# Attention on one core: one of eight groups multiplies its probabilities in one fp32 product, and TensorE's order within a batch is new

### What does this kernel compute?

```python
qh = (q @ Wq.T).reshape(N, S_, HEADS, HEAD_DIM).transpose(0, 2, 1, 3)      # HEADS 32, HEAD_DIM 8
kh = (k @ Wk.T).reshape(N, S_, GROUPS, HEAD_DIM).transpose(0, 2, 1, 3)     # GROUPS 8
vh = (v @ Wv.T).reshape(N, S_, GROUPS, HEAD_DIM).transpose(0, 2, 1, 3)
kh = jnp.repeat(kh, GROUP_HEADS, axis=1)
vh = jnp.repeat(vh, GROUP_HEADS, axis=1)
score = jnp.einsum('bhqd,bhkd->bhqk', qh, kh) / math.sqrt(HEAD_DIM)
attn = jax.nn.softmax(score, axis=-1)
out = jnp.einsum('bhqk,bhkd->bhqd', attn, vh)
out = out.transpose(0, 2, 1, 3).reshape(N, S_, EMBED)
return out @ Wfc.T + bfc
```

### Which lines change?

One of the eight groups (the second of pair 3) is no longer cut: its fp32 probabilities are multiplied with fp32 values (padded with zeros to the width of the three parts) in one product per head. So `phi`, `plo`, the fp16 exponential and the subtraction have half the width for pair 3. TensorE's order of a batch is new, the transposition of the output comes one batch later in the program (behind the first transposed score), and ScalarE copies the transposed output behind the first pair of a batch in place of the last pair of the one before. In the last batch VectorE's residual stands behind the normalisation. The order of `dve_batch` is as it was.

```diff
--- before.py
+++ after.py
@@ -62,6 +62,7 @@
 QR = 2
 VW = 32
 GR = 3
+WHOLE = 3
 ZERO_BY_POOL = 2
 
 
@@ -78,6 +79,10 @@
     out_t = out.rearrange("(b p) d -> p b d", p=P)
     ctx_t = ctxT.rearrange("(k p) t -> p k t", p=P)
 
+    def cut_of(p):
+
+        return GH * S if p == WHOLE else 2 * GH * S
+
     def weight_view(w):
         return w.rearrange("(k p) n -> p k n", p=P)
 
@@ -124,8 +129,10 @@
             qs = [sb(f"qs{i}", [P, QCOLS], f32r, att) for i in range(STACKS)]
             ks = [sb(f"ks{i}", [P, QUADS, HALVES, S], f32r, att) for i in range(STACKS)]
             p32 = [sb(f"p32_{i}", [P, 2 * GH * S], f32, att) for i in range(PR)]
-            phi = [sb(f"phi_{i}", [P, 2 * GH * S], f16, att) for i in range(PR)]
-            plo = [sb(f"plo_{i}", [P, 2 * GH * S], f16, att) for i in range(PR)]
+            phi = [sb(f"phi_{i}", [P, cut_of(i)], f16, att) for i in range(PR)]
+            plo = [sb(f"plo_{i}", [P, cut_of(i)], f16, att) for i in range(PR)]
+
+            V32 = sb("V32", [P, NB, VW], f32, att)
             mx = [sb(f"mx{i}", [P, QUADS, HALVES, GH], f32, att) for i in range(STACKS)]
             mrow = [sb(f"mrow{i}", [HEADS, P], f32r, att) for i in range(STACKS)]
             rden = sb("rden", [P, HEADS // 2], f32, att)
@@ -554,11 +561,12 @@
                     n, r = PAIRS * b + p, p
                     act.wait_ge(st_psum, n + 1)
                     wait(act, pv_done, n - PR + 1)
-                    act.activation(phi[r][:], psST[p % 2][:], ACT.Exp, scale=SCALE).then_inc(phi_made, 1)
+                    cut = cut_of(p)
+                    act.activation(phi[r][:, 0:cut], psST[p % 2][:, 0:cut], ACT.Exp, scale=SCALE).then_inc(phi_made, 1)
                     wait(act, plo_made, n - PR + 1)
                     act.activation(p32[r][:], psST[p % 2][:], ACT.Exp, scale=SCALE).then_inc(p32_made, 1)
-                    if p == 3 and exists(b - 1) and not last(b):
-                        act_oT(b - 1)
+                    if p == 0 and exists(b - 2):
+                        act_oT(b - 2)
 
             batches(act, act_batch, peeled=2)
 
@@ -750,7 +758,7 @@
                     n, r = PAIRS * b + p, p
                     pool.wait_ge(p32_made, n + 1)
                     wait(pool, pv_done, n - PR + 1)
-                    pool.tensor_tensor(plo[r][:], p32[r][:], phi[r][:], ALU.subtract).then_inc(plo_made, 1)
+                    pool.tensor_tensor(plo[r][:, 0:cut_of(p)], p32[r][:, 0:cut_of(p)], phi[r][:, 0:cut_of(p)], ALU.subtract).then_inc(plo_made, 1)
 
             batches(pool, pool_batch)
 
@@ -840,6 +848,8 @@
 
 
             dve.memset(V3[:, :, :, 3 * HD:3 * HD + 1], 1.0)
+            steps.link(dve.memset(V32[:, :, 0:3 * HD], 0.0))
+            dve.memset(V32[:, :, 3 * HD:3 * HD + 1], 1.0)
             dve.memset(warm[:], 1.0).then_inc(warm_made, 1)
             for slot in range(ZERO_BY_POOL, STACKS):
                 dve.memset(ks[slot][:].bitcast(f32), 0.0)
@@ -873,6 +883,7 @@
                 dve.wait_ge(v_psum, c + 1)
                 vps = psV[:, 0:CT, :].rearrange("p t (g d) -> p t g d", g=GROUPS)
                 part = [V3[:, c * CT:(c + 1) * CT, :, HD * i:HD * (i + 1)] for i in range(3)]
+                dve.tensor_copy(V32[:, c * CT:(c + 1) * CT, 0:HD], vps[:, :, 2 * WHOLE + 1, :])
                 steps.link(dve.tensor_copy(part[0], vps))
                 steps.link(dve.tensor_tensor(vres[:], vps, part[0], ALU.subtract))
                 steps.link(dve.tensor_copy(part[1], vres[:]))
@@ -954,17 +965,18 @@
             def last_batch():
 
                 combine(NB - 2, 0)
-                residual(NB - 3)
                 make_rsqrt(slice(0, HT))
                 dve.wait_ge(rsqrt_made, 1)
                 norm_x2(0)
+                residual(NB - 3)
                 combine(NB - 2, 1)
                 x1_stats(NB - 3)
 
             def last_plo(p):
                 dve.wait_ge(p32_made, PAIRS * (NB - 1) + p + 1)
                 dve.wait_ge(pv_done, PAIRS * (NB - 2) + p + 1)
-                dve.tensor_tensor(plo[p][:], p32[p][:], phi[p][:], ALU.subtract).then_inc(last_plo_made, 1)
+                cut = cut_of(p)
+                dve.tensor_tensor(plo[p][:, 0:cut], p32[p][:, 0:cut], phi[p][:, 0:cut], ALU.subtract).then_inc(last_plo_made, 1)
 
             def dve_batch(b, slot, turn):
                 if last(b):
@@ -1370,6 +1382,10 @@
                     g = 2 * p + i // GH
                     v = V3[:, bass.ds(b, 1), g, 0:3 * HD + 1].rearrange("p b d -> p (b d)")
                     to = psO[:, (p % 2) * 2 * GH + i, 0:3 * HD + 1]
+                    if i * S >= cut_of(p):
+                        ins = mm(to, p32[r][:, i * S:(i + 1) * S],
+                                 V32[:, bass.ds(b, 1), 0:3 * HD + 1].rearrange("p b d -> p (b d)"), start=True, stop=True)
+                        continue
                     mm(to, phi[r][:, i * S:(i + 1) * S], v, start=True, stop=False)
                     ins = mm(to, plo[r][:, i * S:(i + 1) * S], v, start=False, stop=True)
                 ins.then_inc(pv_done, 1)
@@ -1392,11 +1408,12 @@
 
                 b, slot, turn = NB - 1, (NB - 1) % STACKS, (NB - 1) // STACKS
                 scores_T(b, 0, slot, turn)
+                transpose_O(b - 2)
                 scores_T(b, 1, slot, turn)
                 values(b - 1, 1)
-                project(b - 2)
                 values(b - 1, 2)
                 scores_T(b, 2, slot, turn)
+                project(b - 2)
                 values(b - 1, 3)
                 scores_T(b, 3, slot, turn)
 
@@ -1405,37 +1422,37 @@
                     return last_batch()
                 one_on, two_on = slot_after(slot, turn, 1), slot_after(slot, turn, 2)
                 scores_T(b, 0, slot, turn)
+                if exists(b - 2):
+                    transpose_O(b - 2)
                 if exists(b + 1):
+                    scores(b + 1, 2, *one_on)
                     scores(b + 1, 3, *one_on)
+                scores_T(b, 1, slot, turn)
                 if exists(b - 1):
                     values(b - 1, 1)
+                if exists(b + 1):
+                    scores(b + 1, 4, *one_on)
+                    scores(b + 1, 5, *one_on)
+                if exists(b - 1):
+                    values(b - 1, 2)
+                scores_T(b, 2, slot, turn)
+                if exists(b + 1):
+                    scores(b + 1, 6, *one_on)
                 if exists(b - 2):
                     project(b - 2)
                 if exists(b + 1):
-                    scores(b + 1, 4, *one_on)
-                    scores(b + 1, 5, *one_on)
-                scores_T(b, 1, slot, turn)
-                if exists(b - 1):
-                    values(b - 1, 2)
-                if exists(b + 1):
-                    scores(b + 1, 6, *one_on)
                     scores(b + 1, 7, *one_on)
-                scores_T(b, 2, slot, turn)
                 if exists(b - 1):
                     values(b - 1, 3)
+                scores_T(b, 3, slot, turn)
                 if exists(b + 1):
                     maxima_T(b + 1, one_on[0])
-                scores_T(b, 3, slot, turn)
                 if exists(b + 2):
                     scores(b + 2, 0, *two_on)
                     scores(b + 2, 1, *two_on)
                 values(b, 0)
-                if exists(b - 1):
-                    transpose_O(b - 1)
-                if exists(b + 2):
-                    scores(b + 2, 2, *two_on)
-
-            for g in range(3):
+
+            for g in range(2):
                 scores(1, g, 1, 0)
 
             pe.wait_ge(xT_made, NC)
```

### Where does the old version spend its time?

How to read it: one execution, slowest core, us unless ns; L and a number is a source line. 1 busy time by engine, 2 the same in 40 slices (tenths; PEclk the granted TensorE clock), 3 DMA queues, 4 the chain that set the end, 5 groups by cost and what they waited for, 6 DMA issues and landing times.

```text
span 459.8 us, 10427 instructions
## 1 busy us (share of the span) xinstructions
PE 404.6 (88%) x3180; PEld 328.8 (72%) x3180; DVE 357.8 (78%) x812; ACT 288.1 (63%) x459; POOL 282.8 (62%) x225
## 2 busy tenths in 40 slices
PE   2999878988999899878979989999999999989952
PEld 1655345666666566557868779999999999968841
DVE  7789967999999999988696987677555778736664
ACT  1767168988988988993372466666666666653210
POOL 8303529999999999940677777740006666037772
PEclk9999857999999999976887999999999999999986
DMA  8886444545435444251635377986567888463342
GB/s 274 307 278 244 143 169 144 152 127 177 148 119 166 147 135 143 93 182 41 228 143 164 139 230 230 295 272 193 180 202 235 267 290 274 150 200 98 102 139 91
DMA packets 74759, 84.04 MB, mean 183 GB/s; under 512 B 7136, under 2 KB 64352, under 8 KB 74720
## 3 DMA queue, kind: packets, MB, share of 16 engines
q1 hardware_dynamic: 67280, 63.87, 43.0%
q0 software_dynamic: 6624, 19.15, 13.0%
q10 hardware_dynamic: 816, 0.52, 0.4%
HBM read 39.99 MB, written 41.68 MB: 178 GB/s over the span
## 4 chain that ended last, share of the span: by engine, by line
PE 42%; DVE 23%; issue 11%; POOL 9%; DMA 8%; SPq 3%; ACT 3%; DVEq 1%; POOLq 0%; ACTq 0%
PE psU L1590 10%; POOL gat L775 9%; DVE mx L828 7%; PE psYB L1612 5%; DMA gat<-sorted_y,idx 4%; PE psS L1274 3%; PE psX L1568 3%; PE psST L1355 3%; DVE osum L934 3%; PE psH L1496 2%; PE psG L1496 2%; PE psY L1476 2%; DVE xres L1219 2%; PE psGT L1602 2%; PE psK L1286 2%
## 5 line engine op out<-in xcount | busy, mean ns | idle before, releaser
L753 POOL TENSOR_TENSOR plo<-p,phi 128x1024 f16<-128x1024 f32 x61 | 129.8, 2148 | 18.9 <-ACT p L559 18.0
L775 POOL DMA_INDIRECT gat<-sorted_y,idx x64 | 63.7, 996 | 82.0 <-DMA sorted_y<-yb 58.6
L764 POOL DMA_INDIRECT sorted_x<-xn,idx x64 | 65.9, 1029 | 39.4 <-DVE idx L1091 20.2
L828 DVE TENSOR_REDUCE mx<-psS 128x4 f32<-128x512 f32 x128 | 83.4, 683 | 7.1 <-PE psS L1274 7.0
L557 ACT ACTIVATE phi<-psST 128x1024 f16<-128x1024 f32 x64 | 65.8, 1027 | 18.5 <-PE psST L1355 17.8
L1590 PE MATMUL psU<-Wex,xbhi 128*128 x376 | 69.8, 283 | 1.7 <-DVE xblo L1195 1.7
L559 ACT ACTIVATE p<-psST 128x1024 f32<-128x1024 f32 x64 | 65.8, 1029 | 0.0
L1274 PE MATMUL psS<-ks,qs 96*128 96x512 f32 x128 | 56.2, 485 | 9.1 <-DVE mx L828 6.2
L1590 PEld LDWEIGHTS psU<-Wex,xbhi 128*128 128x128 f32 x376 | 58.2, 191 | 1.9 <-issue 1.9
L1590 PE MATMUL psU<-Wex,xblo 128*128 x188 | 53.1, 282 | 0.0
L1355 PE MATMUL psST<-qs,ks 128*128 128x512 f32 x128 | 46.1, 445 | 3.0 <-DMA qs<-mrow 2.2
(11 more groups left out here) (191 smaller groups left out, 934.3 us busy)
## 6 DMA issues: line engine op xcount, KB each, us to landing
sorted_x<-zero SPq DMA_DIRECT2D x32, 384.0 KB, 3.2
xn<-sorted_x SPq DMA_DIRECT2D x46, 256.0 KB, 3.8
sorted_y<-yb SPq DMA_DIRECT2D x46, 256.0 KB, 3.2
q_scratch<-qhl SPq DMA_DIRECT2D x24, 256.0 KB, 2.5
qs<-q_scratch SPq DMA_DIRECT2D x32, 192.0 KB, 3.0
W_raw<-in_W SPq DMA_DIRECT2D x14, 384.0 KB, 4.4
W_raw<-in_W POOLq DMA_DIRECT2D x6, 384.0 KB, 4.9
cT<-in_ctxT SPq DMA_DIRECT2D x4, 512.0 KB, 10.7
```

The costliest lines, as they stand in the source:

```text
L753: pool.tensor_tensor(plo[r][:], p32[r][:], phi[r][:], ALU.subtract).then_inc(plo_made, 1)
L764: pool.indirect_dma_start(xs_dram[half], bass.IndirectOffsetOnAxis(ap=idx[:, b, k:k + 1], axis=0), xn2[:, b, :], None).then_inc(scattered[ ...
L775: pool.indirect_dma_start(gat[b % GATS][:, k * D:(k + 1) * D], None, ys_dram[half], bass.IndirectOffsetOnAxis(ap=idx[:, b, k:k + 1], axis=0))\
L828: dve.tensor_reduce(mx[slot][:, :, g // GH, g % GH], psS[g % 2][:].rearrange("p (q t) -> p q t", q=QUADS), AX, ALU.max).then_inc(max_made, 1)
```

### How long did it take before?

| | before |
|---|---|
| median of 3 runs | 462.18 us |
| profiled execution: time, span | 461.53 us, 459.8 us |
| granted TensorE clock, mean | 0.935 |
| busy in the span: PE, DVE, ACT, POOL | 88%, 78%, 63%, 62% |
| GpSimd's subtraction | 61 of 2148 ns, 129.8 us |
| VectorE's maxima | 128 of 683 ns, 83.4 us |

### What happened to the run time?

The kernel now needs 14.7% more time.

| | before | after |
|---|---|---|
| median | 462.02 us | 530.17 us (4 runs, 528.22 to 531.84) |
| ratio | | 1.1471, 95% interval 1.1428 to 1.1514 |
| span of the profiled execution | 459.8 us | 530.1 us |
| granted TensorE clock, mean | 0.935 | 0.838 |

The page of the kernel after: lines of its second part (slices of 13.3 us; the loop over the batches lies in slices 5 to 20), the engines' shares of its chain of waits, and three of its costly groups.

What follows compares the result with a forecast made beforehand. The loop through the row of maxima was to bound each batch: 9.8 to 10.0 us plus 0.35 and 0.5, making 10.7, 1.9 above before; over 13 batches about 24 us, less 2 for overlap: 484 us, range 472 to 493.

Steps and rivals of the forecast that it cites:

- its sum for the period: Per-batch loop of 9.8 to 10.0 us, plus about 0.35 and about 0.5 us of TensorE work: 10.7 us.
- its term for the combination: VectorE's one combination per batch, inside the loop through the row of maxima: put at 1.2 to 1.4 us.
- the third score product behind the transposed score closes a loop: TensorE's next-batch third score product stands behind the first transposed score, which waits for the row: loop of 9.8 to 10.0 us.
- the sum for this part of the loop: Transposed score and output transposition 0.65, score product 0.5, maxima 3.9, statistics 0.4, combination 1.2 to 1.4, transposition 0.15, row 3.0 us.
- the whole loop takes 10.7 us: Batch period in the new order: 10.7 us, 1.9 above the old period of 8.8 us.
- The row held: From the transposition of the maxima to the first transposed score, its wait ending with the row's DMA: 3.0 us.
- the clock stays as it was: TensorE's clock across the batches: unstated; the forecast gave no term or size for a change of clock.
- 2 us come off for partial overlap: Over 13 batches, 2 us taken off the added time of about 24 us.
- the third score product carries the larger part of the loss: The loop closed by this TensorE product gives 9.8 to 10.0 of the 10.7 us period, from 8.8 us.
- VectorE's multiplication keeps its length: Multiplication in VectorE's combination: no separate term; the whole combination was put at 1.2 to 1.4 us.
- GpSimd's relief is worth at most 0.45 us a batch: Halving one GpSimd subtraction frees about 1.1 us a batch; gain at most 0.3 to 0.45 us, limited by VectorE's work.
- the fp32 products cost 0.7 us more a batch: On TensorE, four fp32 products per batch take 0.9 us, for 0.2 saved on eight half-precision ones.

### Why was the prediction wrong in size and right in direction?

The main cause of the 68 us is TensorE's new order. Alone it gave 512.3 us (one run), 51 us over the kernel before; the fp32 product alone gave 465.3 us, 4 us over it (1.0052 to 1.0127 times before). The order closes a loop through the row of maxima: the third score product of a batch now waits behind the transposed score that waits for the DMA of the row. That DMA, 2.33 us, went from 1.9% to 19.2% of the chain of waits. At the full clock a batch takes about 12.0 us in the new order where it took 8.87 (in the changed kernel with added matmuls in the wait two batches ran at the full clock, in 12.0 and 11.8 us). TensorE's clock also falls to half for a part of each batch, and the mean period is 13.6 us. Over the fourteen batches of the loop, as an estimate: (12.0 - 8.87) x 14 = 44 us for the longer loop and (13.60 - 12.0) x 14 = 22 us for the clock, 66 of the 70 us that the span grew. This split sets one batch of a variant against the mean of the changed kernel; it is not two independent causes, as the next points show.

The step of the prediction that failed is its sum for the period, 10.7 us: it has no term for TensorE's clock, and its term for the combination was too small.

- **That the third score product behind the transposed score closes a loop** was right. With that move alone, in the kernel before, the time was 490.4 us (one run), the row's DMA was 18% of the chain, and the batches at nearly the full clock took 10.9 us, where the sum for this part of the loop says 9.8 to 10.0. In the changed kernel VectorE stood up to 2.13 us before the third maximum.
- **That the whole loop takes 10.7 us** was too little; at the full clock it is about 12.0. The term that was mis-sized is the combination (in which VectorE adds the parts of the values products and divides), put at 1.2 to 1.4 us. In the batch of 12.0 us it took 2.5 us (from 128.32 to 130.79), because its multiplication took 1.78 us; 10.7 + 1.2 = 11.9. The row held: from the transposition of the maxima to the next transposed score passed 2.9 us for 3.0. The rest of the sum came out about even on another path. It has six maxima (3.9 us) in VectorE and 0.35 and 0.5 us for the projection and for the fp32 values with the last transposed score. In that batch only three of the six are on the chain; then TensorE's work is, with 0.86 us for the projection and 1.66 for the values and the transposed score.
- **That the clock stays as it was** was never written down, and it was the larger gap in the sum. Every duration was taken from rows at clock 1.00. The change thins TensorE's work in the wait: after it had been busy 0.60 of 1.5, 1.21 of 2, 3.17 of 4 and 0.20 of 1 us, the clock went from 1.00 to 0.50 between 170.5 and 171.5 us, and the projection took 1.71 us for 0.86, the fp32 products 1.73 for 0.90. Both stand in the loop. The mean clock was 0.60 to 0.76 in the batches where before had 1.00. The Trainium skill, "TensorE: Matmul & The Clock Gate", section "HAM oscillation — how this bites in real kernels", describes a kernel whose wait for a DMA in each tile makes every tile start at the lower clock. The trace agrees in part: the clock falls again and again, but the batch that began at 163.04 us began at 1.00, and its clock fell behind a late maximum and not behind the DMA.
- **That 2 us come off for partial overlap** is borne out by nothing: the sum gives 24 us before this deduction, and the fourteen batches took 66.3 us more.
- **That the third score product carries the larger part of the loss** (9.8 to 10.0 of the 10.7 us, from 8.8) was not borne out, though the loop is real. With it alone put back the changed kernel still took 530.6 us (one run), with the row's DMA off the chain: its one batch at the full clock took 10.2 us, the others mostly 13.7 at a clock near 0.6. With the last transposed score and the output transposition put back into the wait as well, three blocks in all, it took 509.3 us, and batches of about 9.5 and 14.3 us took turns. With six added matmuls in each wait for the row the kernel with the one product put back had seven of fourteen batches at the full clock in place of one, and those took 9.3 to 12.3 us; the time fell only from 530.6 to 522.9 (one run each), as the other batches took 13.8 to 16.8 us.
- **That VectorE's multiplication keeps its length** is in the sum too, and it did not. In the loop of before it took 0.3 to 1.0 us. Of the eleven batches that ran wholly at the full clock in the variants of the changed kernel, eight had no multiplication over 0.85 us. In the other batches one took 1.0 to 2.3 us each, but for the short ones of the kernel with three blocks put back. There the two multiplications took 1.5 and 1.9 us in a batch of 14.3 us and 0.29 each in one of 9.6. The clock and this wait go together in the traces; whether the late multiplication makes the clock fall, or the slower batch makes the multiplication late, is not shown.
- **That GpSimd's relief is worth at most 0.45 us a batch** was right as a bound and it came to nothing; GpSimd's idle time ahead of the subtraction rose from 18.9 to 100.3 us.
- **That the fp32 products cost 0.7 us more a batch** was right for TensorE alone (0.90 us for 0.2). In the old order they cost 0.1 us of period, as the period had been set by VectorE, whose multiplication fell from 647 to 326 ns. In the new order the same change was worth 530.2 - 512.3 = 18 us; the products are 8.9% of its chain, and at half clock they take 1.73 us. Their weight loads took 191 to 242 ns each, the fp16 ones 96 to 102. The Trainium skill, "TensorE: Matmul & The Clock Gate", section "Weight-path perf modes — Fast Weight Load (FWL) and DoubleRow", says that the faster loading of weights is off for FP32; the trace agrees.

Open is what holds the remaining 44 us of the variant with three blocks put back (509.3 us) over the fp32 product in the old order (465.3 us). The moves that it keeps are the projection between the last two score products, the second and third transposed scores further ahead in the batch, and ScalarE's later copy; no run separated them, nor the clock from the wait of VectorE's multiplication.

### What carries over to other kernels?

In a software pipeline over in-order engines, follow the round trip that leaves the engines (here the row by DMA) and list what each engine still has to do while it is on its way; work moved from before that wait to behind it can lengthen every period, and here one block of 0.5 us cost 28 us in all. Price a new order at both clocks of TensorE: here the order left thin stretches in each period, a part of each batch ran at half clock, and undoing one move showed no gain at all. A batch that happened to run at the full clock helps to tell what the order itself costs, but look at what else was short in it.

### What did the hardware show that was not expected?

- VectorE's multiplication of two SBUF tensors (128x128) took 0.29 us when GpSimd was idle and up to 2.1 us when GpSimd's subtraction ran. It ends just behind the end of the instruction that GpSimd was in. Two cases from the timeline of after:

```profile
156.38 2.13 POOL L761 TENSOR_TENSOR plo<-p,phi 128x1024 f16<-128x1024 f32 x1 [3.64 <-ACT p L567]
...
157.58 1.08 DVE L950 TENSOR_TENSOR O<-osum,rden 128x128 f32<-128x128 f32 x1
...
163.95 0.29 DVE L950 TENSOR_TENSOR O<-osum,rden 128x128 f32<-128x128 f32 x1
164.21 1.15 POOL L761 TENSOR_TENSOR plo<-p,phi 128x512 f16<-128x512 f32 x1 [0.86 <-ACT p L567]
```

  The first ends at 158.66, 0.15 us behind GpSimd's 158.51; the second ran with GpSimd idle. The Trainium skill, "SBUF — State Buffer", section "SBUF: two separate sides", has VectorE and GpSimd share a pair of ports that one of them locks for its whole instruction, where VectorE's has two inputs in SBUF; the trace agrees. In the old order the multiplication took 0.65 us on average (647 ns). In the new one its second half took 1.1 or 1.8 us in each batch between 100 and 180 us, on the loop, though GpSimd had less work. That the block is the reason was read from these ends; no run took it away.
- The clock stayed at half through a long busy stretch: in the variant with the third score product put back, TensorE was busy 0.79 to 1.00 of each us from 138.9 to 147.9 us and had 0.50 throughout; then it rose.
